# Feed-forward stage of a vision tower: own wait counts, token transposes outside the two-bank rotation, exponentials in two stages, another order of three TensorE steps

### What is the reference?

```python
def _L0_ffn_ref(x, phi, w1, b1, w2, b2):          # 4 experts, 256 slots each, hidden width 768
    logits = jnp.einsum('bnd,esd->bnes', x, phi)
    B, N, E, S = logits.shape
    dispatch = jax.nn.softmax(logits, axis=1)
    combine = jax.nn.softmax(logits.reshape(B, N, E * S), axis=-1).reshape(B, N, E, S)
    slots = jnp.einsum('bnd,bnes->besd', x, dispatch)
    h = jax.nn.gelu(jnp.einsum('besd,edh->besh', slots, w1) + b1[None, :, None, :])
    y = jnp.einsum('besh,ehd->besd', h, w2) + b2[None, :, None, :]
    out = jnp.einsum('besd,bnes->bnd', y, combine)
    return out
...
h = _layernorm(h + _L0_ffn_ref(h, ...), axis=-1)
```

### Which lines change?

The two exponentials, one item before (`exp` at 4.95: first the combine weights `C`, then the tokens' `LT`), become two: `expt` at 4.95 and `expc` one stage later at 5.95. The order inside a stage, before `w`, `w2`, `zt`, becomes `w`, `zt`, `w2` (`zt` at 1.25 in place of 1.4). The token transposes `y` leave the rotation and get the free columns of the bank of `z`; the rotation is counted over `IN_TURN` alone. `ready()` looks an item up in the stage before when it isn't in this one, where before the wait fell back to all the jobs of the stage before.

```diff
@@ -1031,21 +1031,22 @@
 STAGES = 2 * EXPERTS
 ROTATING = 2
 JOBS = ("y", "l", "t", "w", "cd", "zt")
+IN_TURN = ("l", "t", "w", "cd", "zt")
 
 
 def pair_items():
 
     items = [(item, at - STAGES) for item, at in (
         (("y", 0), 0.5), (("y", 1), 1.5), (("l", 0), 2.5), (("l", 1), 3.5),
-        (("t", 0), 3.55), (("t", 1), 4.65), (("exp",), 4.95), (("dt",), 5.95))]
+        (("t", 0), 3.55), (("t", 1), 4.65), (("expt",), 4.95), (("expc",), 5.95), (("dt",), 5.96))]
     for s in range(STAGES):
         items += [(("h", s), s), (("z", s), s + 1.1), (("ze", s), s + 1.1), (("w", s), s - 1.8),
-                  (("w2", s), s + 2.3), (("zt", s), s + 1.4)]
+                  (("w2", s), s + 2.3), (("zt", s), s + 1.25)]
     items += [(("cd", e), 2 * e - 1.4) for e in range(EXPERTS)]
     return items + [(("sum",), 7.95), (("out",), STAGES + 1.35), (("norm",), STAGES + 2.5)]
 
 
-ORDER = ("h", "z", "ze", "w", "w2", "out", "zt", "y", "l", "cd", "t", "exp", "dt", "sum", "norm")
+ORDER = ("h", "z", "ze", "w", "w2", "out", "zt", "y", "l", "cd", "t", "expt", "expc", "dt", "sum", "norm")
 
 def ffn_stage(pairs):
 
@@ -1068,7 +1069,16 @@
 JOBS_BEFORE_0 = len(jobs_of((1,)))
 JOBS_BEFORE_1 = JOBS_BEFORE_0 + len(jobs_of((0, 1)))
 STAGE_JOBS = len(jobs_of((-1, 0, 1)))
-assert STAGE_JOBS % ROTATING == 0
+
+
+def turns_of(pairs):
+
+    return [x for x in jobs_of(pairs) if x[1][0] in IN_TURN]
+
+
+TURNS_BEFORE_0 = len(turns_of((1,)))
+TURNS_BEFORE_1 = TURNS_BEFORE_0 + len(turns_of((0, 1)))
+assert len(turns_of((-1, 0, 1))) % ROTATING == 0
 
 
 class Stage:
@@ -1076,13 +1086,17 @@
 
     def __init__(self, j, parity, pairs):
         self.j, self.parity = j, parity
-        self.events, self.jobs = ffn_stage(pairs), jobs_of(pairs)
+        self.pairs, self.events, self.jobs = pairs, ffn_stage(pairs), jobs_of(pairs)
         self.fixed = isinstance(j, int) and j < 1
+        self.before = jobs_of(((1,) if j == 0 else ()) if self.fixed else (-1, 0, 1))
         if self.fixed:
             self.first = JOBS_BEFORE_0 if j == 0 else 0
+            self.turn = TURNS_BEFORE_0 if j == 0 else 0
         else:
 
-            self.first = JOBS_BEFORE_1 - (JOBS_BEFORE_0 if pairs == (-1,) else 0)
+            last = pairs == (-1,)
+            self.first = JOBS_BEFORE_1 - (JOBS_BEFORE_0 if last else 0)
+            self.turn = TURNS_BEFORE_1 - (TURNS_BEFORE_0 if last else 0)
 
     def times(self, r, per, more):
 
@@ -1098,12 +1112,29 @@
             return self.first + n if self.first + n > 0 else None
         return self.times(-1, STAGE_JOBS, self.first + n)
 
-    def bank(self, n):
-        return (self.first + n) % ROTATING
+    def bank(self, r, ev):
+
+        return (self.turn + turns_of(self.pairs).index((r, ev))) % ROTATING
+
+    def free(self, r, ev):
+
+        turns = turns_of(self.pairs)
+        n = turns.index((r, ev))
+        if n >= ROTATING:
+            return self.job(self.jobs[turns[n - ROTATING]] + 1)
+        before = list(self.before)
+        if not before:
+            return None
+        earlier = [i for i, x in enumerate(before) if x[1][0] in IN_TURN][n - ROTATING]
+        return self.job(earlier + 1 - len(before))
 
     def ready(self, r, *items):
 
-        return self.job(max([self.jobs[r, i] + 1 for i in items if (r, i) in self.jobs], default=0))
+
+        done = [self.jobs[r, i] + 1 for i in items if (r, i) in self.jobs]
+        done += [self.before[r + 1, i] + 1 - len(self.before) for i in items
+                 if (r, i) not in self.jobs and (r + 1, i) in self.before]
+        return self.job(max(done)) if done else None
 
 
 def ffn_phase(nc, a, Y1, ident, out):
@@ -1167,6 +1198,10 @@
 
         ps = ctx.enter_context(nc.psum_tensor("psf", [P, 8, 512], F32))
         HB, ZB, OB, MB = 0, 4, 5, 6
+
+        def bank(g, r, ev):
+            return ps[:, MB + g.bank(r, ev), :] if ev[0] in IN_TURN else ps[:, ZB, HH:512]
+
 
         par_phi = sem("f_par_phi")
         par = sem("f_par")
@@ -1300,9 +1335,9 @@
                     kind, i = ev[0], ev[1] if len(ev) > 1 else None
                     s = (g.parity + r) % 2
                     if kind in JOBS:
-                        n = g.jobs[r, ev]
-                        b = ps[:, MB + g.bank(n), :]
-                        wait(pe, m_cp, g.job(n - ROTATING + 1))
+                        b = bank(g, r, ev)
+                        if kind in IN_TURN:
+                            wait(pe, m_cp, g.free(r, ev))
                     if kind == "h":
                         e, cols = i // 2, slice(HH * (i % 2), HH * (i % 2) + HH)
                         wait(pe, m_cp, g.ready(r, ("w", i), ("cd", e)))
@@ -1316,6 +1351,8 @@
                     if kind == "z":
                         wait(pe, h_act, g.times(r, 2 * STAGES, 2 * i + 2))
                         wait(pe, z_cp, g.times(r, STAGES, i))
+                        if i < 2:
+                            wait(pe, m_cp, g.ready(r + 1, ("y", i)))
                         for c in range(2):
                             for img in range(2):
                                 ins = mm(ps[IMG[img], ZB, 0:HH], CT[:, i // 2 % 2, c, IMG[img]], HF[:, 2 * (i % 2) + c, img, :],
@@ -1337,6 +1374,8 @@
                         ins.then_inc(w_mm, 1)
                     if kind == "y":
                         wait(pe, yp, g.times(r, 1, 1))
+                        if i:
+                            wait(pe, m_cp, g.ready(r, ("y", 0)))
                         ins = nc.tensor.transpose(b[:, 0:P], YP[:, s, P * i:P * i + P], ident[:, :])
                     if kind == "l":
                         wait(pe, m_cp, g.ready(r, ("y", 0), ("y", 1)))
@@ -1394,10 +1433,11 @@
                         act.activation(R[:, i // 2 % 2, 0, HH * (i % 2):HH * (i % 2) + HH], b[:, 0:HH], ACT.Copy).then_inc(w_hi, 1)
                     if kind == "cd":
                         act.activation(D[:, i % 2, 0, :], b[:, 0:SLOTS], ACT.Copy).then_inc(d_hi, 1)
-                    if kind == "exp":
+                    if kind == "expc":
                         wait(act, negmax, g.times(r, 1, 1))
                         wait(act, olink, g.times(r - 2, OLINKS, CS_READ))
                         act.activation(C[:, s, :], LS[:, :], ACT.Exp, bias=mx[:, 1:2]).then_inc(c_ex, 1)
+                    if kind == "expt":
                         wait(act, lt_sub, g.times(r, 2, 2))
                         act.activation(LT[:, :, :, :], LT[:, :, :, :], ACT.Exp).then_inc(lt_ex, 1)
                     if kind == "h":
```

### What does the profiler show before the change?

One profiled execution on the slowest core, in us unless ns is written; L12 is line 12 of the kernel. 1 busy time (PEld: TensorE's weight loads), 2 busy tenths in 40 slices (PEclk: granted clock), 3 DMA queues, 4 the chain that ended last, 5 costly groups with the idle time before them and its releaser, 6 DMA issues.

```text
span 2764.4 us, 49646 instructions
## 1 busy us (share of the span) xinstructions
PE 2457.7 (89%) x18518; PEld 1598.8 (58%) x18518; DVE 1289.6 (47%) x2922; ACT 1144.3 (41%) x1722; POOL 132.3 (5%) x236
## 2 busy tenths in 40 slices
PE   3999899999989874189999999999999999999998
PEld 1554535445353443167666666666766667666676
DVE  5333242333323235445555555555555555555554
ACT  0445344443535220244544444444444444544443
POOL 3000000000000000200000000000000000000000
PEclk9999999999999885589999999999999999999999
DMA  4435353443605000400000000000000000000000
GB/s 26 52 52 81 46 81 35 70 61 47 89 12 90 0 0 0 101 1 3 1 1 2 1 2 1 1 2 1 2 1 2 2 1 2 1 2 1 1 2 3
DMA packets 70722, 61.03 MB, mean 22 GB/s; under 512 B 42737, under 2 KB 50450, under 8 KB 70623
## 3 DMA queue, kind: packets, MB, share of 16 engines
q1 hardware_dynamic: 59800, 59.32, 14.5%
q10 hardware_dynamic: 10825, 0.31, 0.7%
HBM read 18.58 MB, written 2.41 MB: 8 GB/s over the span
## 4 chain that ended last, share of the span: by engine, by line
PE 48%; ACT 6%; DVE 2%; issue 2%; SPq 0%; DMA 0%; ACTq 0%; POOL 0%; DVEq 0%; POOLq 0%
PE psf L1321 12%; PE psf L1313 10%; PE psf L1352 9%; PE psf L1335 8%; PE psf L1344 3%; PE psf L1327 3%; ACT HF L1407 2%; PE psf L1358 2%; ACT L1400 1%; ACT L1407 1%; PE psf L1361 1%; DVE ZT L1503 1%; ACT C L1400 1%; ACT LT L1402 1%; PE psf L1349 0%
## 5 line engine op out<-in xcount | busy, mean ns | idle before, releaser
L1407 ACT ACTIVATE HF<-psf 128x768 f32<-128x768 f32 x512 | 387.4, 808 | 260.4 <-PE psf L1313 259.8
L1321 PE MATMUL psf<-HF,CT 128*64 128x384 f32 x2048 | 386.9, 499 | 0.0
L1313 PE MATMUL psf<-R,FD 64*128 64x384 f32 x3072 | 340.6, 353 | 44.1 <-DVE ZT L1503 22.6
L1313 PEld LDWEIGHTS psf<-R,FD 64*128 64x128 f32 x3072 | 257.9, 185 | 90.2 <-issue 56.7
L1352 PEld LDWEIGHTS psf<-FW,YT 128*128 128x128 f32 (+1 forms) x1280 | 211.3, 189 | 153.6 <-issue 151.7
L1352 PE MATMUL psf<-FW,YT 128*128 128x384 f32 (+1 forms) x1280 | 293.1, 358 | 1.7 <-DVE LT L1489 1.7
L1335 PE MATMUL psf<-FW,ZT 128*128 128x192 f32 x1536 | 291.9, 325 | 0.7 <-DVE ZT L1503 0.7
L1464 DVE TENSOR_TENSOR R<-psf,R 128x384 fp32r<-128x384 f32 x256 | 142.8, 558 | 292.6 <-ACT R L1394 292.6
L1335 PEld LDWEIGHTS psf<-FW,ZT 128*128 128x128 f32 x1536 | 259.0, 189 | 2.7 <-issue 1.8
L1394 ACT ACTIVATE R<-psf 128x384 fp32r<-128x384 f32 x256 | 125.7, 491 | 325.8 <-PE psf L1352 325.8
L1500 DVE COPY ZS<-psf 128x384 f32<-128x384 f32 x256 | 142.6, 557 | 229.4 <-PE psf L1321 218.6
(11 more groups left out here) (245 smaller groups left out, 2911.1 us busy)
## 6 DMA issues: line engine op xcount, KB each, us to landing
GQ<-G SPq DMA_DIRECT2D x196, 192.0 KB, 5.0
X<-in_x SPq DMA_DIRECT2D x42, 224.0 KB, 5.8
out_tokens<-fo SPq DMA_DIRECT2D x64, 36.8 KB
FW<-in_fw SPq DMA_DIRECT2D x1, 2304.0 KB, 16.1
X<-in_x SPq DMA_DIRECT2D x72, 14.0 KB, 5.7
C<-in_fw SPq DMA_DIRECT2D x2, 384.0 KB
HF<-in_fw SPq DMA_DIRECT2D x4, 192.0 KB
PH<-in_phi SPq DMA_DIRECT2D x1, 512.0 KB, 4.9
```

The lines of the kernel that those rows point to most:

```text
L1313: ins = mm(ps[:, HB + 2 * c + img, 0:HH], D[IMG[img], e % 2, pd, P * c:P * c + P], R[IMG[img], e % 2, pr, cols], start=(n == 0), stop=(n = ...
L1321: ins = mm(ps[IMG[img], ZB, 0:HH], CT[:, i // 2 % 2, c, IMG[img]], HF[:, 2 * (i % 2) + c, img, :], start=(c == 0), stop=(c == 1))
L1407: act.activation(HF[:, 2 * (i % 2) + c, :, :], ps[:, HB + 2 * c:HB + 2 * c + 2, 0:HH], ACT.Gelu_apprx_tanh).then_inc(h_act, 1)
```

### How long did it take before?

| | before |
|---|---|
| median of 3 runs | 2765.62 us (2764.55 to 2767.4) |
| the profiled execution | 2766.21 us |
| its span in the profile | 2764.4 us |
| TensorE busy (matmuls) | 2457.7 us, 89% |
| VectorE busy | 1289.6 us, 47% |
| ScalarE busy | 1144.3 us, 41% |
| 1440 to 2760 us: TensorE busy | 1262.36 of 1320 us, granted clock 1.00 |

### Did it help?

Slower: a run takes 1.3% more time than it did.

The kernel after took 2800.37 us (median, 2797.9 to 2803.15) against 2765.53 us in the same rounds: ratio 1.0126, 95% interval 1.011 to 1.0142, slower by 35 us. The forecast of 2794 us, slower, held, but more by its sum than by its terms, as the traces show.

The account below looks back on a forecast made before the run. TensorE was taken to set the feed-forward pace, about 48 us a pair of images. Terms -1.33 + 1.05 + 1.02 + 0.15 = +0.9 us a pair, over 31 to 32 pairs +29 us: 2794 us, range 2771 to 2807.

Parts of the forecast that it names:

- The wait before the first hidden product goes: Feed-forward, first hidden product: TensorE's wait for the copy of transposed z, about 0.73 us a pair, goes.
- The wait at one transpose of the dispatch weights goes: Feed-forward, one transpose of the dispatch weights: its 0.6 us wait goes, since the copy of z runs under the third product.
- The transposes of z wait behind the sum chain: Where the combine-weight sum holds VectorE, the copy of z ends only 0.1 us sooner, the weight product 0.7: about +1.05 us.
- The token exponential must load its table after its wait, so the GELU comes 1.02 later: ScalarE, feed-forward: 1.28 us load begins after the wait; exponential near 2009.16, GELU and next hidden product 1.02 us later.
- The combine exponential nearly fits: ScalarE, next stage: the combine exponential with two table loads nearly fits, costing +0.15 us a pair.
- a load issued ahead of its wait that makes the GELU 0.3 us earlier: Strongest way to the other side: table load ahead of its wait, GELU 0.3 us earlier instead of 1.0 later, about 2753 us.

### Why was the prediction right, and which of its terms were not?

The kernel became 35 us slower (2800.4 against 2765.5 us, ratio 1.0126) mainly because the combine exponential was moved one stage later. A pair of images is eight stages, counted from 0. In stage 6 this exponential, its two table loads of 1.28 us (the exponential's and, behind it, the GELU's) and the GELU hold ScalarE, so that it reads the weight product from PSUM 1.6 us too late, and the transposes of the dispatch weights need that product's PSUM bank. With the two exponentials together again and all else of the change kept, the kernel took 2758.7 us; with nothing but the split added to the kernel before, it took 2803.9 us against 2764.1. So the split costs 40 to 42 us.

Point by point, in us for each pair of images; stage times are means over 28 pairs:

- *The wait before the first hidden product goes: -0.73.* Right where it was looked for: with nothing but the product's own wait count added to the kernel before, stage 7 fell by 0.80 us. But the next stage 0 gave 0.30 of it back, and the kernel took 2744.3 in place of 2764.1 us.
- *The wait at one transpose of the dispatch weights goes: -0.6.* It is gone from the waits, but the reason given, that the copy of transposed z now runs under the third product, wasn't needed: with the transposes of z put back behind the third product the wait stayed away. The token transposes no longer take a turn in the two banks, which is what is left to explain it.
- *The transposes of z wait behind the sum chain: +1.05.* Right in mechanism; the wait is 0.76 on average. Without the new order the kernel took 2778.5 us, 22 less. What the order gains, 0.31 at the transposes of the logits in stage 4, comes back as 0.32 more of waiting for the GELU in stage 5.
- *The token exponential must load its table after its wait, so the GELU comes 1.02 later.* This step failed. It took the rule from a table load at the top of the attention phase's loop. In the feed-forward loop the load began 1.91 us before the signal for the data, and stage 5 took 5.78 us against 5.80. With the load forced behind the wait that stage took 1.36 longer, and the kernel 2839.1 us, 39 more: the term would have been real and even larger, but its condition wasn't met.
- *The combine exponential nearly fits: +0.15.* This step failed too, and it is the main cause. The estimate looked only at whether the GELU ends before the hidden product after it. It overlooked that the next reading of a shared bank, by ScalarE, stands in the queue behind the GELU, and that this stage, unlike the one before it, has a job that wants that bank. Measured: +1.65.
- *Left out:* the combine product of stage 2 now has to wait until VectorE has read the token transpose from its bank, and that stands behind the 1.5 us output chain: +0.79. With the output chain moved behind it alone, the kernel took 2775.5 us, 25 less.

The same terms, put together by part of the change:

| part, us a pair | forecast | measured |
|---|---|---|
| own count of the hidden product | -0.73 | -0.50 |
| token transposes out of the rotation | 0 | -0.19 |
| transposes of z ahead of the third product | -0.6 + 1.05 = +0.45 | +0.61 |
| exponentials in two stages | +1.02 + 0.15 = +1.17 | -0.33 + 1.65 = +1.32 |
| sum | +0.89 | +1.24 |

The first part is measured on the kernel before, the third on the kernel after; the fourth came out the same on both. The second is what is left if the parts simply add, and no run measures it by itself. The forecast of slower was right because the split was indeed the costly part, with nearly the size that was forecast. But that size is luck: in the stage that was blamed (5) the split gains 0.33, and the whole cost lies in the stage after it. The prediction had named the alternative itself, a load issued ahead of its wait that makes the GELU 0.3 us earlier. That did hold: with the split alone stage 5 fell from 5.80 to 5.46 us. It didn't give its 2753 us, because stage 6 then lost 1.65. In the second part, too, two sizes that the forecast didn't have nearly cancel, as the next paragraph tells.

What the run times leave open: the token transposes were never taken out of the rotation by themselves. What that does can only be read from stages, between the kernel before with the own count added and the kernel after with the transposes of z put back. Stage 0 falls from 6.88 to 6.00 us and stage 1 from 5.26 to 5.17, and stage 2 gives 0.79 back. No run puts the three repairs (exponentials together, output chain later, old order) into one kernel either.

### What carries over to other kernels?

When work moves to another stage on an engine with idle time, follow what that engine does next for others: here ScalarE was idle half of the time, and still a reading of PSUM 1.6 us late in the wrong stage cost 40 us. Look for a stage whose next bank turn has slack, and count a bank that two jobs share as a new dependency on whatever stands before its evacuation. Before pricing a table load, see whether it can begin ahead of the signal that its operation waits for; a load in another loop of the same kernel didn't tell it here. And test such a sum part by part: this one was near the measured time although both terms for the split were wrong.

### What did the runs show of the hardware?

- A change of table cost ScalarE its 1.28 us and nothing more: in the kernel after, the GELU starts 0.01 us after the load's end (2026.46 + 1.28, 2027.75), and the load 0.02 us after the exponential. The Trainium skill ("ScalarE: Activation LUTs", section "What ACT_TABLE_LOAD costs") adds about 1.38 us of drain to each switch; the trace disagrees, and the measurement decides.
- In the kernel after, the load for the token exponential began 1.91 us before the signal for the data, and the exponential 0.03 us after that signal: the 1.28 us were hidden. With a second, long fulfilled wait put between them the load began behind the signal, the exponential 1.39 us after it, and the kernel took 39 us more (2839.1 against 2800.4). The same page (section "Step-by-step: what each stage is for") says that the compiler places the load right before the operation; the traces agree, since ScalarE runs nothing between the two, and they add that the load need not wait for what the operation waits for. In the attention phase of the kernel before, a load began only after 5.56 us of idle time, which ended with TensorE's writing of the tile that its operation reads; why the two loops differ is not shown.
